# The 0/1 mask products of the attention probabilities moved from VectorE to GpSimd

### What is the reference?

```python
# x: (16, 2048, 1024); 16 query heads, 4 key/value heads of 64; WINDOW = 512
def attn(x, Wq, Wkv, Wproj):
    q = heads(x @ Wq.T); k, v = split(x @ Wkv.T)
    q = q / (norm(q) + EPS); k = k / (norm(k) + EPS)
    q = q * cos + rotate_half(q) * sin
    k = k * cos + rotate_half(k) * sin
    mask = (cols <= rows) & (cols > rows - WINDOW)
    attn = softmax(where(mask, q @ k.T / sqrt(64), -inf))
    return (attn @ v) @ Wproj.T
def ffn(x, w1, b1, w2, b2):                 # 1024 -> 4096 -> 1024
    return relu(x @ w1 + b1) @ w2 + b2
x = x + layernorm(attn(layernorm(x)))
x = x + layernorm(ffn(layernorm(x)))
```

### Which lines change?

The function `mask` goes from VectorE's program to GpSimd's, with the same operands and a semaphore `g_mask` in place of `v_mask`. In a tile, GpSimd does the first mask product, the LayerNorm output `ln3_out`, the rest of the first half's masks, the LayerNorm output `ln1_out`, the second half's masks, and then the addition.

```diff
 # pool_program (GpSimd)
+            def mask(i, s):
+                n = STEP0[i] + s
+                which = s % len(chunks_of(i))
+                e.wait_ge(S["a_exp"], n + 1)
+                e.tensor_tensor(heads(E[n % 3][:], 8), heads(E[n % 3][:], 8),
+                                masks[:, which * 128:(which + 1) * 128].unsqueeze(1).broadcast_to((128, 8, 128)),
+                                OP.mult).then_inc(S["g_mask"], 1)
...
             for i in range(NTILES + 2):
+                masked = [s for s in range(steps_of(i)) if is_masked(i, s)]
+                per_half = len(masked) // 2
+                for s in masked[0:1]:
+                    mask(i, s)
                 if 2 <= i <= NTILES + 1:
                     ln3_out(i - 2)
+                for s in masked[1:per_half]:
+                    mask(i, s)
                 if i + 2 < NTILES:
                     ln1_out(i + 2)
+                for s in masked[per_half:]:
+                    mask(i, s)
...
 # pe_program, attend
                 if is_masked(i, s):
-                    e.wait_ge(S["v_mask"], MASKS[n + 1])
+                    e.wait_ge(S["g_mask"], MASKS[n + 1])
...
 # dve_program (VectorE): the same function mask is taken out, and its call
                 for s in range(n):
-                    if is_masked(i, s):
-                        mask(i, s)
                     for p in positions_at(i, s):
                         piece(i, p)
```

More of the change, by code:

```diff
@@ L86 @@
     "v_const", "v_ln1", "v_ln2", "v_ln3", "v_ln4", "v_t1", "v_ss", "v_qkn", "v_rope", "v_t2",
-    "v_mask", "v_y", "v_pj", "v_t3", "v_z", "v_out",
-    "g_ln1", "g_x1", "g_ln3",
+    "v_y", "v_pj", "v_t3", "v_z", "v_out",
+    "g_mask", "g_ln1", "g_x1", "g_ln3",
 )
@@ L661, in t2_out @@
                 e.tensor_copy(qT[j % 2][:, part * 512:(part + 1) * 512], t12[:, 0:512]).then_inc(S["v_t2"], 1)
[L663 to L669, removed]
             def y_out(k):
```

### What did one profiled run look like?

How to read it: one execution, slowest core, us unless ns; L and a number is a source line. 1 busy time by engine, 2 the same in 40 slices (tenths; PEclk the granted TensorE clock), 3 DMA queues, 4 the chain that set the end, 5 groups by cost and what they waited for, 6 DMA issues and landing times.

```text
span 1689.6 us, 23992 instructions; the slowest of 8 cores (1681.6 to 1689.6 us)
## 1 busy us (share of the span) xinstructions
PE 1523.9 (90%) x7888; PEld 630.3 (37%) x7888; DVE 757.3 (45%) x1426; ACT 641.1 (38%) x1081; POOL 125.5 (7%) x124
## 2 busy tenths in 40 slices
PE   2567799999999989999999999994799999999998
PEld 0222233333333333333333333342344444444443
DVE  2465655555555645555555555430013333333333
ACT  1235456565565445655555555541310000000000
POOL 2011011010110111101101010010000000000000
PEclk8678999999999999999999999997899999999999
DMA  9952122121221222212212112249454244424421
GB/s 186 165 100 75 38 72 92 63 75 63 81 95 63 75 81 94 76 64 75 101 63 76 63 67 96 65 112 184 151 197 159 106 174 175 172 90 162 176 85 51
DMA packets 35638, 175.73 MB, mean 104 GB/s; under 512 B 3984, under 2 KB 4000, under 8 KB 33088
## 3 DMA queue, kind: packets, MB, share of 16 engines
q1 hardware_dynamic: 32400, 117.98, 19.8%
q0 software_dynamic: 3120, 56.22, 14.2%
HBM read 129.61 MB, written 67.11 MB: 116 GB/s over the span
## 4 chain that ended last, share of the span: by engine, by line
PE 70%; DVE 11%; issue 5%; DMA 4%; ACT 4%; ACTq 4%; DVEq 2%; POOL 0%; SPq 0%; POOLq 0%
PE FB L433 16%; PE YS L493 13%; PE SS L493 13%; PE DQ L349 6%; PE YS L391 4%; PE DK L339 4%; PE SS L372 3%; PE DQ L410 3%; DMA hs<-sb_hst 3%; ACTq L503 3%; PE YS L396 2%; PE DQ L433 2%; DVE sb_qn L637 2%; ACT sb_E L528 2%; DMA sb_wq<-wq 2%
## 5 line engine op out<-in xcount | busy, mean ns | idle before, releaser
L433 PE MATMUL FB<-sb_ln3T,sb_w 128*128 128x512 bf16 x1856 | 441.5, 381 | 15.6 <-ACT sb_hst L544 12.7
L528 ACT ACTIVATE sb_E<-SS 128x1024 bf16<-128x1024 f32 x280 | 285.5, 1020 | 116.4 <-PE SS L372 116.1
L544 ACT ACTIVATE sb_hst<-FB,sb_b1f 128x512 bf16<-128x512 f32 x232 | 159.4, 687 | 311.3 <-PE FB L433 277.1
L433 PEld LDWEIGHTS FB<-sb_ln3T,sb_w 128*128 128x128 bf16 x1856 | 173.9, 98 | 222.4 <-issue 35.8
L502 ACT ACTIVATE sb_st<-sb_st,sb_epsc 128x1 f32<-128x1 f32 x128 | 36.9, 288 | 444.5 <-DVE sb_st L775 425.7
L349 PE MATMUL DQ<-sb_wq,sb_lnT 128*128 128x512 bf16 x512 | 124.9, 389 | 9.9 <-DMA sb_wq<-wq 9.9
L391 PE MATMUL YS<-sb_E,sb_VR 128*64 128x512 bf16 x560 | 114.9, 406 | 15.5 <-DVE sb_yT L677 15.5
L627 DVE TENSOR_REDUCE sb_st<-sb_sq 128x8 f32<-128x512 bf16 (+1 forms) x96 | 57.0, 594 | 150.3 <-ACT sb_sq L515 150.3
L667 DVE TENSOR_TENSOR sb_E<-sb_E,sb_masks 128x1024 bf16<-128x1024 bf16 x112 | 77.2, 689 | 105.3 <-ACT sb_E L528 104.0
L372 PE MATMUL SS<-sb_qT,sb_KT 64*128 64x512 bf16 x560 | 110.8, 392 | 8.4 <-ACT sb_E L528 8.4
L770 DVE TENSOR_TENSOR sb_w<-SS,sb_w 128x512 f32<-128x512 f32 x32 | 22.1, 691 | 210.8 <-PE SS L493 114.4
(11 more groups left out here) (77 smaller groups left out, 1530.5 us busy)
## 6 DMA issues: line engine op xcount, KB each, us to landing
hs<-sb_hst SPq DMA_DIRECT2D x64, 512.0 KB, 3.2
sb_xa<-x SPq DMA_DIRECT2D x32, 512.0 KB, 5.9
sb_xr<-x SPq DMA_DIRECT2D x32, 512.0 KB, 6.6
sb_w<-w POOLq DMA_DIRECT2D x8, 2048.0 KB, 46.6
x1s<-sb_xr SPq DMA_DIRECT2D x32, 512.0 KB, 2.7
sb_hb<-hs POOLq DMA_DIRECT2D x4, 4096.0 KB, 17.1
sb_w<-hs POOLq DMA_DIRECT2D x4, 4096.0 KB, 17.1
sb_w<-x1s SPq DMA_DIRECT2D x32, 512.0 KB, 4.4
```

Source lines behind the costliest of these rows:

```text
L433: ins = e.matmul(f_bank(f)[:, :], w1[:, off:off + 128], ln3T[sup % 2][:, c * 512:(c + 1) * 512], start=(c == 0), stop=(c == 7))
L528: e.activation(E[n % 3][:, :], SS[:, :], AF.Exp, scale=0.125).then_inc(S["a_exp"], 1)
L544: e.activation(hst[b % 2][:, (f % 4) * 512:(f % 4) * 512 + 512], f_bank(f)[:, :], AF.Relu, bias=b1f[:, m:m + 1]).then_inc(S["a_f"], 1)
```

### What were the times without the change?

| | before |
|---|---|
| median of 3 runs | 1694.55 us (1692.09 to 1762.3) |
| the profiled execution, its own time | 1691.61 us |
| span of its slowest core (core 7) | 1689.6 us (cores: 1681.6 to 1689.6) |
| mean granted TensorE clock, core 7 | 0.967 |
| busy: PE / DVE / ACT / POOL | 1523.9 / 757.3 / 641.1 / 125.5 us |
| 330 to 1245 us: PE / DVE / ACT / POOL busy | 847.1 / 422.7 / 483.2 / 83.5 us of 915 |
| chain that ended last: PE / DVE / ACT / POOL | 70% / 11% / 4% / 0% |

### Did it help?

Slower: a run takes 2.4% more time than it did.

| | before | after |
|---|---|---|
| median of 4 runs | 1693.32 us (1691.22 to 1762.3) | 1728.66 us (1726.73 to 1747.57) |
| ratio | | 1.0238, 95% interval 1.0149 to 1.0327 |
| the profiled execution, its own time | 1691.61 us | 1728.5 us |
| span of its slowest core (core 7) | 1689.6 us | 1727.0 us |
| mean granted TensorE clock, core 7 | 0.967 | 0.959 |

The medians are over all runs; the ratio leaves out the one run that was disturbed, that of 1762.3 us. The change made the kernel slower, by some 35 us as the medians go; whether by more than 2%, the interval leaves open. First the waits of TensorE after, from 70 to 1290 us (the columns are those of the earlier trace rows); L408, L378 and L356 answer to L391, L361 and L339 of before.

What follows compares the result with a forecast made beforehand. TensorE was taken to set the pace, busy 847 of 915 us between 330 and 1245 us. Half the gain (at most 14 us) and half the loss (12 to 24 us) nearly cancel: 1693 us, range 1674 to 1728.

Steps and rivals of the forecast that it cites:

- the product's own time: GpSimd's two-input mask product: estimated at 2.4 us, twice the 1.21 us of its one-input LayerNorm output.
- The 3.9 us that were free for them: Tightest place: the exponential ends at 715.70 us, TensorE wants the product at about 719.6 us; 2.4 us fit undisturbed.
- Its way to 1750 us: Strongest way to a slower kernel: about 5 us a GpSimd product, three late per full tile, some 2.4 us a tile.
- the place: The stretch where rotary products, also SBUF to SBUF, run for 2.5 us beside GpSimd's product; the two might hold each other up.
- near 720.7 us, a microsecond late: End of GpSimd's product if it and the rotary products hold each other up; 24 times, 12 to 24 us lost.
- the expected gain at `sb_yT`: TensorE's wait for the attention output, behind a mask and the rotary step: about 10 of 15.5 us may come back.
- The forecast's full price for the hold: GpSimd's product a microsecond late beside the rotary products, 24 times: 12 to 24 us lost.
- a gain of at most 14 us: TensorE waits given back behind the masks in VectorE's order: about 10 us for sb_yT and 4 for sb_lnT.
- a loss of 12 to 24 us: GpSimd's product and the rotary products hold each other up, so the product comes a microsecond late, 24 times.
- `sb_lnT`: TensorE's wait for this VectorE output: about 4 of 10.6 us may come back.

### Why was the prediction wrong?

The forecast was 1693 us, with at most 1728; the kernel took 1728.66 us, 1.0238 times the time before (1.0149 to 1.0327).

**The main cause.** One of GpSimd's four mask products in a full tile runs beside VectorE's rotary step, and VectorE's cosine product hardly proceeds while it runs: 2.72 us instead of 0.83. The attention output (`sb_yT`) stands behind the rotary step in VectorE's program, so TensorE's wait for it grew from 15.5 to 44.8 us. Two runs show that this product is the cause: with it alone put back on VectorE the kernel took 1695.49 us (ratio 1.0028), and with it alone on GpSimd 1718.5 us (1.0171). A third shows the mechanism: with that product cut to half its columns (the mask of the other half left out) the hold and the wait in a full tile both shrank by 0.97 us, as much as the product, and the kernel took 1693.84 us (1.0008).

**Right: the product's own time.** The forecast took twice the 1.21 us of a LayerNorm output, 2.4 us; it took 2.12 us undisturbed and 2.80 at most, and TensorE waited for GpSimd's products for 3.1 us in all. The 3.9 us that were free for them sufficed. Its way to 1750 us, products of about 5 us that come late, did not occur.

**Right: the place.** The forecast named the rotary step's stretch as the tightest, and said that the two might hold each other up.

**The step that failed: who is held, and what hangs on it.** The forecast let GpSimd's product be the one that ends late, "near 720.7 us, a microsecond late", and only perhaps. In nearly every full tile it is VectorE's cosine product that is held, because GpSimd's product starts earlier (by 0.08 us in the full tile shown), and for nearly the product's whole length. The rotary step delays the attention output, and this turns the expected gain at `sb_yT` (10 of 15.5 us) into a loss of 29.3 us. The forecast had counted that gain and the loss as independent of each other and halved both; they fell on the same wait. VectorE gained some 0.7 us by the mask that it no longer does ahead of the rotary step and lost 1.89 us in it, and the difference is about the 1.17 us by which a full tile grew.

The forecast's full price for the hold, a microsecond in each of 24 tiles, is close to the 25 us that this product cost by itself, but it was put on TensorE's wait for GpSimd's products, which came to 3.1 us only; that it is close is luck. Half of a gain of at most 14 us and half of a loss of 12 to 24 us, as it took them, give 1693.6 to 1699.6 us from the 1694.55 us known then, so that 1693 was at the hopeful end.

The Trainium skill's "SBUF — State Buffer" (section "Who interferes with whom") says that a VectorE instruction with two SBUF inputs contends with a GpSimd instruction that reads SBUF, that this contention is an exclusive lock on a shared port pair, and that issue order decides who blocks. The traces agree as to the order and the length of the hold: 2.72 us with a product of 2.12 us ahead, 1.75 us with one of 1.15 us, and 2.79 us on GpSimd's side where VectorE's addition came 0.02 us first. That it is the ports, no run here shows.

**Not in the forecast: the holds by the next product.** Some 10 of the 35 us need GpSimd's product for step 6, too, and lie in four tiles. In tiles 6 and 25 it holds the rotary step a second time: these took 39.67 and 40.00 us instead of 35.05 and 35.53, and with the step-5 product back on VectorE 35.12 and 35.54. In tiles 4 and 5, whose steps are shorter, it holds the rotary step also where the step-5 product is on VectorE: 65.44 us then, 66.12 in the changed kernel, 59.15 before. TensorE's longest wait there is 4.5 us (2.4 before); behind the 3.46 us of tile 25 it worked at a granted clock of 0.58 for some 3 us (eight matmuls in 3.08 instead of 1.90 us). TensorE's busy time grew by 10.4 us in all; how much of that comes from these stretches was not worked out.

**Right, and small: `sb_lnT`.** Of the 10.6 us that TensorE waited for `sb_lnT`, a LayerNorm output turned by TensorE and copied by VectorE, 6.5 came back; the forecast said 4. It went with the other three products: with the step-5 product alone moved the wait stayed at 10.6 us, with the others alone moved it fell to 2.7 us. The kernel was not faster for it (1695.49 us).

### What carries over to other kernels?

Before work goes to GpSimd, look in the timeline for what VectorE does in the same microseconds: here a VectorE product of two SBUF operands waited for GpSimd's product to its end, or the other way round, and a start 0.02 us earlier decided it. A product with slack of its own can still cost time through what is queued behind the held instruction, so ask which VectorE output TensorE waits for next. Here three of the four products could move for 0.3%, and the one beside the rotary step alone cost 1.7%; no version was faster than the kernel before.

### What did the runs show of the hardware?

- The hold goes with the length of GpSimd's product: in the full tiles shown the cosine product ended 0.68 us after it, with 2.12 us as with 1.15 us, while it takes 0.83 us alone. On all eight cores the median cosine product took 2.72 us with all the products on GpSimd and 0.83 with this one back on VectorE.
- Beside a running GpSimd product, VectorE instructions of other forms kept their time in the full tile shown: the attention output (one input from PSUM, one from SBUF) took 0.68 us, the statistics of a PSUM bank 0.69 us.
- A bf16 product of 128x1024 took 0.69 us on VectorE and 2.12 us on GpSimd, three times as long. The Trainium skill's "GPSIMD Engine Reference" (section 3.1) has 1.96 for an fp32 addition; for these bf16 operands the measurement decides.
